# A decoder layer with routed experts: GpSimd adds part of the result rows, and one more piece of the last shared batch stands ahead of the experts' loop

### Which function is being tuned?

```python
def _L0_ffn_ref(x, w_router, w1, w3, w2, sw1, sw3, sw2):
    b, s, d = x.shape
    xf = x.reshape(b * s, d)
    probs = jax.nn.softmax(xf @ w_router, axis=-1)
    top_vals, top_idx = jax.lax.top_k(probs, TOP_K)        # TOP_K = 2
    gates = top_vals / jnp.sum(top_vals, axis=-1, keepdims=True)
    onehot = jax.nn.one_hot(top_idx, N_EXPERTS, dtype=xf.dtype)
    cw = jnp.einsum('tk,tke->te', gates, onehot)
    h1 = jnp.einsum('td,edh->eth', xf, w1)
    h3 = jnp.einsum('td,edh->eth', xf, w3)
    y = jnp.einsum('eth,ehd->etd', jax.nn.silu(h1) * h3, w2)
    out = jnp.einsum('etd,te->td', y, cw)
    out = out + jax.nn.silu(xf @ sw1) * (xf @ sw3) @ sw2
    return out.reshape(b, s, d)
# ...
x = x + _L0_ffn_ref(_layernorm(x, axis=-1), ...)
```

### What was edited?

Two of the four hidden pieces of the last batch stand ahead of the experts' loop on TensorE, ScalarE and VectorE, not one. The result rows of the first three loads (six tiles) are added by GpSimd, six additions of 128 x 512 values, once its last scatter is issued; VectorE adds the rest, ten additions, behind the last two hidden products rather than between three of them. The store of the first batch waits for GpSimd, that of the second for both engines, that of the third for VectorE.

```diff
-SHARED_PIECES = 1
+SHARED_PIECES = 2
+BY_POOL = 3
...
@@ sync @@
             for b in range(B - 1):
-                sp.wait_ge(combined, 2 * (b + 1))
+                sp.wait_ge(pool_combined, min(BY_POOL, 2 * (b + 1)))
+                if 2 * (b + 1) > BY_POOL:
+                    sp.wait_ge(combined, 2 * (b + 1) - BY_POOL)
                 sp.dma_start(y_out[b], xs[:, QT * b:QT * (b + 1), :]).then_inc(x3_stored, 16)
...
@@ gpsimd, behind its last scatter @@
+            pool.wait_ge(e_added, 2 * SHARED_FIRST)
+            for k in range(BY_POOL):
+                two = xs[:, 2 * k:2 * k + 2, :]
+                pool.wait_ge(y_loaded[k], 16)
+                nc.gpsimd.tensor_tensor(two, two, y_choice[:, k, 0, :, :], ALU.add).then_inc(pool_combined0, 1)
+                pool.wait_ge(pool_combined0, k + 1)
+                nc.gpsimd.tensor_tensor(two, two, y_choice[:, k, 1, :, :], ALU.add).then_inc(pool_combined, 1)
...
@@ vector @@
             for b in range(SHARED_FIRST):
-                hidden(b + 1, range(1))
+                hidden(b + 1, range(1 if b < SHARED_FIRST - 1 else SHARED_PIECES))
                 add_shared(b)
...
                 else:
-                    dve.wait_ge(combined0, k + 1)
+                    dve.wait_ge(combined0, k + 1 - BY_POOL)
                 nc.vector.tensor_tensor(two, two, y_choice[:, k, i, :, :], ALU.add).then_inc((combined0, combined)[i], 1)
...
             dve.wait_ge(e_added, 2 * SHARED_FIRST)
-            hidden(SHARED_FIRST, range(SHARED_PIECES, 2))
-            combine_halves(0, 1)
-            hidden(SHARED_FIRST, range(2, 3))
-            combine_halves(1, 3)
-            hidden(SHARED_FIRST, range(3, 4))
-            combine_halves(3, 2 * B)
-            dve.wait_ge(combined, 2 * B)
+            hidden(SHARED_FIRST, range(SHARED_PIECES, FC))
+            combine_halves(BY_POOL, 2 * B)
+            dve.wait_ge(combined, 2 * B - BY_POOL)
             add_shared(B - 1)
...
@@ tensor @@
             turn_rows(0, 0, 1, 6)
             turn_rows(1, 1, 1, 7)
+            shared_hidden(3, range(1, SHARED_PIECES))
             shared_out(2, range(1, 2))
```

More of the change, by code:

```diff
@@ L156, in decoder_layer @@
         yg = region_a[:, 0:TOP * NT * D].rearrange("p (n d) -> p n d", d=D)
+        y_choice = yg.rearrange("p (k t i) d -> p k i t d", k=2 * B, i=TOP)
         gs = gt
@@ L248, in decoder_layer @@
         combined0, combined = sem("combined0"), sem("combined")
+        pool_combined0, pool_combined = sem("pool_combined0"), sem("pool_combined")
         x_in = x.rearrange("b (t p) d -> b p t d", p=P)
@@ L1141, in _ @@
             copy_hidT(MT - 1, (MT - 1) % 2)
-            y_choice = yg.rearrange("p (k t i) d -> p k i t d", k=2 * B, i=TOP)
             def combine(k, i):
```

### What did one profiled run look like?

The page is one execution under the profiler, slowest core; times in us unless marked ns, Lnnn a source line. Parts: engine busy times, 40 slices in busy tenths (PEclk is TensorE's granted clock), DMA queues, the critical chain, the costliest instruction groups (busy, mean ns, idle before and its releaser), DMA issues.

```text
span 915.5 us, 17815 instructions
## 1 busy us (share of the span) xinstructions
PE 881.8 (96%) x6270; PEld 520.5 (57%) x6271; DVE 525.3 (57%) x929; ACT 413.4 (45%) x1097; POOL 213.6 (23%) x257
## 2 busy tenths in 40 slices
PE   5999999999999998999999999999999999999997
PEld 3676777667777665333333333465566666666664
DVE  6556666666667888687888898652222222222225
ACT  2755544555445445576777778511122222222220
POOL 1644511122115244012000000047211111111110
PEclk9999999999999999999999999999999999999999
DMA  8931120000002210225333421632311111111107
GB/s 252 230 85 43 53 75 19 21 6 17 8 1 53 53 36 19 76 59 151 92 97 102 115 59 49 220 126 98 72 35 46 46 46 43 39 44 46 46 24 281
DMA packets 71461, 68.23 MB, mean 75 GB/s; under 512 B 15986, under 2 KB 62482, under 8 KB 71410
## 3 DMA queue, kind: packets, MB, share of 16 engines
q1 hardware_dynamic: 68002, 58.20, 22.8%
q0 software_dynamic: 3408, 9.34, 2.9%
HBM read 44.48 MB, written 22.88 MB: 74 GB/s over the span
## 4 chain that ended last, share of the span: by engine, by line
PE 87%; DVE 8%; ACT 1%; issue 1%; DMA 1%; SPq 1%; POOL 1%; ACTq 0%; DVEq 0%; POOLq 0%
PE ps L1632 15%; PE ps L1646 7%; PE ps L1323 6%; PE ps L1309 6%; PE ps L1215 6%; PE ps L1199 6%; PE ps L1562 6%; PE ps L1268 6%; PE ps L1206 5%; PE ps L1291 5%; PE ps L1256 3%; PE ps L1234 3%; PE ps L1243 3%; PE ps L1593 3%; DVE xnm L895 2%; PE ps L1638 2%
## 5 line engine op out<-in xcount | busy, mean ns | idle before, releaser
L895 DVE TENSOR_REDUCE xnm<-ps 128x2 f32<-128x1024 f32 x128 | 153.8, 1220 | 31.4 <-PE ps L1291 31.0
L768 ACT ACTIVATE region_b<-ps 128x512 f32<-128x512 f32 x256 | 146.7, 594 | 51.1 <-PE ps L1309 47.9
L1632 PE MATMUL ps<-region_a,xn 128*128 x312 | 143.9, 604 | 0.1
L693 ACT ACTIVATE region_a<-ps,nmax 128x128 f32<-128x128 f32 x256 | 90.5, 366 | 83.2 <-DVE nmax L862 83.2
L578 POOL TENSOR_TENSOR region_a<-region_a,rinv 128x512 f32<-128x512 f32 x64 | 66.5, 1040 | 196.9 <-DVE rinv L868 196.9
L1133 DVE TENSOR_TENSOR region_b<-region_b,ps 128x512 f32<-128x512 f32 x39 | 26.8, 688 | 137.9 <-ACT region_b L828 137.9
L1309 PE MATMUL ps<-region_b 98*128 98x512 bf16 x256 | 96.7, 387 | 3.4 <-DMA region_b<-xmT 1.9
L1632 PEld LDWEIGHTS ps<-region_a,xn 128*128 128x128 f32 x312 | 56.3, 190 | 61.2 <-issue 58.7
L671 POOL DMA_INDIRECT ydst<-xn,dest x39 | 37.8, 970 | 207.6 <-ACT xn L834 207.6
L828 ACT ACTIVATE region_b<-ps 128x512 f32<-128x512 f32 x39 | 23.3, 597 | 136.1 <-PE ps L1632 136.1
L1323 PE MATMUL ps<-region_b 128*32 128x256 f32 x1024 | 82.0, 393 | 0.0
(11 more groups left out here) (145 smaller groups left out, 1189.3 us busy)
## 6 DMA issues: line engine op xcount, KB each, us to landing
region_a<-in_L_ffn_w_dram SPq DMA_DIRECT2D x16, 512.0 KB, 3.6
region_b<-scr_k SPq DMA_DIRECT2D x96, 64.0 KB, 2.6
xsort<-zrow SPq DMA_DIRECT2D x1, 4992.0 KB, 21.6
xn<-xsort SPq DMA_DIRECT2D x39, 128.0 KB, 2.0
region_b<-in_L_ffn_w_dram SPq DMA_DIRECT2D x8, 512.0 KB, 8.0
region_a<-ydst SPq DMA_DIRECT2D x8, 512.0 KB, 7.2
region_a<-in_L_attn_w_qkv_dram SPq DMA_DIRECT2D x16, 192.0 KB, 2.9
scr_k<-region_a SPq DMA_DIRECT2D x24, 128.0 KB
```

Of the source, the lines that this page charges most:

```text
L768: nc.scalar.activation(ex[:, k % 2, h, :], ps[:, 4 + u % 2, :], ACT.Exp).then_inc(ex_ready, 1)
L895: nc.vector.tensor_reduce(xnm[:, par, h, 2 * q2:2 * q2 + 2], ps[:, bank:bank + 2, :], AXX, ALU.max, negate=True).then_inc(nmax_ready, 1)
L1632: mm = nc.tensor.matmul(ps[:, bank, :], xgT[:, par, c, :], we[:, c, :], start=(c == 0), stop=(c == DC - 1))
```

### How fast was the old version?

| | |
|---|---|
| median of 3 runs | 918.06 us (914.92 to 924.31) |
| the profiled execution: its own time | 917.25 us |
| its span | 915.5 us |
| TensorE (PE) busy | 881.8 us, 96% |
| VectorE (DVE) busy | 525.3 us, 57% |
| ScalarE (ACT) busy | 413.4 us, 45% |
| GpSimd (POOL) busy | 213.6 us, 23% |
| granted TensorE clock | 0.998 |
| loads of the result rows (`region_a<-ydst`) | 8 issues of 512 KB |

### What did the forecast say?

TensorE was taken to bound the kernel up to its end, then the load and store queue. Loads issued 3.45 us later, landing near 911.1, plus 5.5 us of stores and a landing, gave about 1.9 us lost: 919.8 us, range 915.5 to 924.0.

### What happened to the run time?

Change in run time: +0.38%.

The changed kernel takes 923.09 us (median of 16 runs, 919.26 to 926.38) where the kernel before took 920.64 us (16 runs, 914.92 to 925.18). The ratio is 1.0038, 95% interval [1.0022, 1.0053]: 0.4% slower, 3.5 us with 2.0 to 4.9 (the ratio times 920.64). The ratio is formed from all runs and isn't the quotient of the two medians, which differ by 2.5 us. The profiled execution took 923.01 us and has a span of 921.3 us.

The account below looks back on a forecast made before the run.

Parts of the forecast that it names:

- The moved piece doesn't vanish but delays the loop by 3.45 us: Ahead of the experts' loop: TensorE works without a pause, so the loop and everything behind it start 3.45 us later.
- The wait of the output product shrinks from 2.50 us to 1.4 us: Behind the loop: with six tiles' additions on GpSimd, TensorE's output product waits only for a SiLU and a product.
- The last load lands 12.2 us behind the first issue: Result rows behind the loop: 4.2 MB at 382 GB/s, issued at 898.9, the last load landing near 911.1.
- Behind the last load VectorE needs four additions, two of result rows and two shared ones, 2.8 us: Tail on VectorE: 4 x 0.69 us, ending at 913.9 instead of 912.9; by that chain the end is 916.5.
- The queue of loads and stores decides the end: Tail on the DMA engines: 2.1 MB of stores follow the loads, 5.5 us from 911.1, plus a landing, near 917.4.
- GpSimd's six additions, 1.04 us each, end near 909: Behind the loop on GpSimd: six additions of result rows from 902.7 end near 909, in time for the queue.
- The sum: Whole kernel: about 1.9 us lost, 0.2%, for 919.8 us; within 1% had chance 0.93.
- the main term: Ahead of the loop: the moved piece delays the loop and the loads behind it by 3.45 us.
- the terms behind the loads: Tail: last load near 911.1, VectorE done at 913.9, stores landed near 917.4.
- The strongest way to be slower, the two engines holding each other up at 2.5 us for an addition: Tail: GpSimd and VectorE contend in SBUF, GpSimd ends near 918, kernel about 924 us; slower by over 1%: chance 0.05.

### Why was the prediction only partly right?

The main cause of the loss is the piece of the shared network that moved ahead of the experts' loop. TensorE has no gap there, so the loop and its last scatter come 3.5 us later (3.9 us became 7.4 us between the turning of the first rows and the loop), and with them the eight loads of the result rows, on which the end hangs. With GpSimd's additions and VectorE's new order but the piece in its old place the kernel took 919.93 us against 919.78 of the kernel before, ratio 0.9998 [0.9979, 1.0018]; with both parts of the change 1.0038 [1.0022, 1.0053]. The difference, 0.40% or 3.7 us, is the piece. The profiles agree: from the turning of the first sorted rows to the end it is 267.3 us in the changed kernel and 263.5 with the piece in its old place (262.7 in the kernel before). With the piece moved and no additions on GpSimd the kernel was slower too: by 0.49% [0.30, 0.68], and by 0.26% [0.01, 0.51] with VectorE's last two products put ahead of its additions.

What the forecast had wrong is the stage behind the loop. From the issue of the loads to the end it gave 18.5 us, 1.5 us less than the 20.0 of the kernel before: the last load landed at 12.2, then the queue of stores took 5.5 and a landing 0.8. The trace has 21.2 us: the last load landed at 14.2, and the 7.0 us behind it were set by VectorE's additions, not by the queue.

Point by point:

- **The moved piece doesn't vanish but delays the loop by 3.45 us.** Right: 3.5 us in the traces, and the loads were issued 4.6 us later on the two profiles' clocks, about 1.2 us of it from executions that differ ahead of the change. TensorE isn't quite without a pause in the loop (it waits 1.3 us near its start and 0.9 us near its end in the kernel before), but the moved piece filled neither: TensorE was busy 233.2 us of the loop in both.
- **The wait of the output product shrinks from 2.50 us to 1.4 us.** Right: 1.45 us. TensorE ended its last work at 912.4, with 912.2 before. It gave nothing, since TensorE no longer ended last: the last shared additions started 4.9 us behind it.
- **The last load lands 12.2 us behind the first issue** (911.1 less 898.9). Missed: 14.2 us, and it had been 13.6 us before, when the eighth load, issued at 899.0, landed 10.1 us later. So this term could have been read in the profile before, and it is the largest miss of the sum. 4.2 MB at the full 382 GB/s are 11.0 us; the forecast doesn't say where its other 1.2 us come from. The full rate leaves out that the first 4 us behind the issue move little: the stretches of 2 us of the kernel before show 188 GB/s in 896 to 898 and 363 only from 898.
- **Behind the last load VectorE needs four additions, two of result rows and two shared ones, 2.8 us.** Missed: it was done with its result rows 2.9 us behind the last landing and with everything 4.2 us behind it. It had a backlog: beside GpSimd its additions took 0.76, 1.06 and 1.75 us, where alone one takes 0.68. With GpSimd's third pair of additions cut to 8 of 256 columns (the rest left out), VectorE was through 1.3 us sooner and the span ended 1.3 us sooner behind the issue (19.9 instead of 21.2); 0.3 us of it may be the last load, which landed that much sooner. There, without a backlog, three additions of result rows were left behind the last landing, not two.
- **The queue of loads and stores decides the end.** This step failed. DMA was at 1.01 of its engines' time in 912 to 914, but at 0.84 and 0.81 in the two stretches of 2 us behind it, because the last stores waited for VectorE. Once issued, the last two landed after 2.2 and 2.3 us; in the kernel before it was 2.1. With fewer columns on GpSimd the kernel ended earlier, with the same loads and stores. What decides is VectorE, which has the last load to wait for and, beside GpSimd, a backlog.
- **GpSimd's six additions, 1.04 us each, end near 909.** Missed: the 1.04 us belonged to a product with a broadcast input. Here an addition takes 1.26 us, and 1.72 and 1.59 us where VectorE adds too; the last ended at 912.4, of which 1.2 us are this execution's later start.
- **The sum.** 1.9 us lost was forecast, 3.5 us (2.0 to 4.9) measured. The direction and the main term held; the terms behind the loads were too small. From the loads' issue to the end the forecast had 18.5 us (917.4 less 898.9) and the profile has 21.2. The forecast time of 919.8 us also started from a median of three runs, 918.06 us; that of sixteen is 920.64, so it stands below the kernel before although it was meant 1.9 us above.
- **The strongest way to be slower, the two engines holding each other up at 2.5 us for an addition.** The mechanism is real, its size was not: an addition on GpSimd took at most 1.72 us, and the two engines cost each other 1.0 to 1.3 us by the traces, not 5.

How the two engines hold each other up can be read in the changed kernel's rows. GpSimd's last two additions ended at 910.77 and 912.43; VectorE's, begun at 910.25 and 911.2, ended at 911.31 and 913.0, each 0.5 to 0.6 us behind GpSimd's end. VectorE's hidden product at 904.43, whose second input lies in PSUM, ran beside a GpSimd addition (903.92 to 905.18) and took its usual 0.69 us. The Trainium skill, in "SBUF — State Buffer", section "Who interferes with whom", says that a VectorE instruction with two SBUF inputs contends with a GpSimd instruction that reads SBUF, that the port pair they share is an exclusive lock and the order of issue decides who blocks, and that a VectorE instruction with at most one SBUF input doesn't contend (outside the two-port modes). The times above agree for both kinds of instruction.

What stays open: by the times, no difference is shown between the changed kernel and those with less work for GpSimd (1.3 us are 0.14% of the time, and the intervals are 0.3 to 0.5% wide); the 1.3 us rest on the traces of single executions. By the two traces the changed kernel is 4.6 us slower from the turning of the first sorted rows on, 3.5 us by the piece and 1.2 behind the issue of the loads, where the ratio of the times gives 3.5 us with 2.0 to 4.9. Whether GpSimd's additions with the piece in its old place lose about 1 us, as the trace has it, or nothing, as the median has it, isn't settled. Nor was VectorE's new order run by itself, with neither the piece nor GpSimd's additions; no kernel that was run was shown to be faster than the kernel before.

### What carries over to other kernels?

Before moving work of the limiting engine ahead of a loop, look at what the loop's last step releases: where the engine has no gap, work put ahead delays that step by its whole length (3.5 us here), and a chain of load, addition and store behind it isn't shortened by less work for the engine there. Where an engine in order has work of two kinds, work that another engine waits for goes ahead of work that waits for loads. And an addition of two SBUF operands that goes from VectorE to GpSimd should not run beside such additions on VectorE: compare when the two will really be at work.

### What was unexpected of the hardware?

With the piece moved and no other change TensorE stood idle for 6.08 us ahead of its output product, and its granted clock fell from 1.00 to 0.50, that is from 2.4 to 1.2 GHz. The same 32 matmuls then took 9.54 us instead of 7.14: a wait of 6 us cost 2.4 us more.

GpSimd's addition of 128 x 512 fp32 values took 1.26 us where VectorE's took 0.68, 1.85 times as long. The Trainium skill, in "GPSIMD Engine Reference", section "4.1 Engine selection", has about twice as slow for operations of two inputs; the trace agrees.
